# Thirteen of nineteen weight loads on ScalarE's queue, and a new order of calls, in a four-layer graph network kernel

## The chip, the cores and the metric

One Trainium2 chip; the kernel runs on 8 of its cores, with 8 of the 64 graphs on each and no exchange between cores. The metric is device time in microseconds of the slowest core, as the median of several runs. The kernel before takes 400.25 us (median of 3 runs, 399.84 to 401.17).

## The reference

64 graphs of 128 nodes with 384 features, each with its adjacency matrix `adj`. Four layers, and after each the layernorm of x plus what the layer gives:

```python
x = _layernorm(x + L0(x, adj))   # attention, 12 heads of 32, masked by adj, with + beta * adj
x = _layernorm(x + L1(x, adj))   # two steps: softmax(h h') * adj, then three linear maps by
                                 # upper triangle, diagonal and lower triangle, norm, relu
x = _layernorm(x + L2(x, adj))   # attention with 2 * adj added to the scores, then Wo
x = _layernorm(x + L3(x, adj))   # two steps: left and right scores, exp(u) * adj, linear, norm, relu
```

All in float32. There are 19 weight matrices of 384 x 384, numbered in the kernel as 0 to 2 (q, k, v of L0), 3 to 8 (left, self and right map of the two steps of L1), 9 to 12 (q, k, v, o of L2) and 13 to 18 (left, right and linear map of the two steps of L3).

## The kernel before, in words

The eight graphs of a core go in four pairs. An index `k` from 0 to 3 is a pair in L0 and L1, and `k` from 4 to 7 is the same four pairs in L2 and L3; `g` is 0 or 1 within the pair. So `head_scores(5, 1)` is the second graph of pair 1 in L2. Layers of different pairs overlap: while one pair is in L1, the next is still in L0, and from about 205 to 243 us the last pairs of L1 meet the first pairs of L2.

Each engine runs one hand-written list of calls in order (TensorE from L852, ScalarE from L1427, VectorE, GpSimd from L2894, and the sync engine's list, L514 to L592). Engines are joined by semaphores alone: each call waits for counts of others and then issues its instructions. Nothing is reordered at run time, so a call that waits holds up what stands behind it on its engine.

A product of float32 values is made of three matmuls: both factors are split in a high and a low part, and low x high, high x low and high x high are added up (`split_matmul`, L104 to L106). For a weight matrix m, `load_matrix(m)` brings it to one of two raw buffers (`raw_place`, L384), `split_high(m)` on ScalarE (L1244) writes the high part, and `split_low(m)` on VectorE (L1791) the low one. A raw buffer is free again when the low part before is done, so the load of m waits for `low_split` at m - 2 (L447 to L455). TensorE waits for the low part before its first product with m (`Weights.need`). Activations are split the same way (`x_high` on ScalarE, `x_low` on VectorE, and others).

Attention for one graph goes: `transpose_x`, `project_q`, `project_k`, `project_v` on TensorE; `q_out`, `k_out` on ScalarE and `v_out` on VectorE; `head_scores` (24 small matmuls, L666) into four PSUM banks; `score_max` on VectorE (L1839), which adds the mask, takes each row's maximum and frees the banks; `exponentials` on ScalarE (L1306). Then the probabilities must be turned, which is done in one of two ways. For half of the graphs TensorE transposes them (`transpose_probs`, L677, into the banks that the scores had). For the eight graphs of `BLOCK_GRAPHS` (L410) VectorE turns blocks of 32 x 32 (`turn_probs`, L1857), three DMAs write them to DRAM (`write_probs`, L503), and four read them back in the turned place (`read_probs`, L512). That is the exchange; the graphs are (2,1), (3,0), (3,1), (4,0), (4,1), (6,1), (7,0) and (7,1). In L2, GpSimd scales the probabilities ahead of it. `heads_product` (24 small matmuls, L695) needs the turned probabilities. In L2, `out_high` and `out_low` (L1885) split its result, and `project_out` multiplies with Wo. Each layernorm ends with `normalise(j)` on ScalarE; for L1's results (j from 8 on) the transposes of the next layer wait for it.

All large DMAs are issued by the sync engine's queue in the order of its list: x, `adj`, weights, the rows (biases, gains and shifts), the exchange, and at the end the stores. ScalarE issues three tiny rows at the start and no other DMA.

## Time and profile before

| | before |
|---|---|
| median of 3 runs | 400.25 us (399.84 to 401.17) |
| profiled execution | 399.04 us |
| its span, slowest of 8 cores | 397.3 us (cores: 395.4 to 397.3) |
| mean granted clock of TensorE, by core | 0.989 to 0.992 |
| TensorE busy | 374.4 us (94%) |
| VectorE (DVE) busy | 296.2 us (75%) |
| ScalarE (ACT) busy | 228.7 us (58%) |
| GpSimd (POOL) busy | 204.3 us (51%) |

The profile is one execution on the slowest core. PE is TensorE's matmuls and PEld its weight loads; SPq and ACTq are the DMA issues of the sync engine and of ScalarE. L666 is line 666 of the kernel. Times in a timeline are microseconds from the start of the span. Behind an arrow stands what ended a wait; "issue" is idle time for which the profile shows no releaser, which is also what a wait for a DMA to land looks like.

### The profile page before, as it was taken

The numbers are of one execution on the slowest core, as the hardware profiler recorded it, in microseconds if no ns is written. First come the engines' busy times: TensorE is split into PE (matmuls) and PEld (weight loads), VectorE is DVE, ScalarE is ACT, GpSimd is POOL, SyncE is SP. The second block draws the span as 40 slices with busy tenths as digits, with TensorE's granted clock in tenths as the row PEclk, the third lists the DMA queues.
The fourth block names the chain that finished last, engine by engine and source line by source line (L and its number), as shares of the span: only waits on it lengthen the run. The fifth ranks groups of instructions, "written<-read, shape, count | busy, mean of one in ns | idle before, by whom it ended". The sixth has DMA issues, their size and how long they took to land.

```text
span 397.3 us, 9216 instructions; the slowest of 8 cores (395.4 to 397.3 us)
## 1 busy us (share of the span) xinstructions
PE 374.4 (94%) x3089; PEld 344.0 (87%) x3089; DVE 296.2 (75%) x1071; ACT 228.7 (58%) x721; POOL 204.3 (51%) x303
## 2 busy tenths in 40 slices
PE   7989999999999989999999789999999999999980
PEld 6889989999988978999988688999899999998860
DVE  2453877778878877978999877987995575559686
ACT  3589989854518322424538786959673344354552
POOL 2402161352326564578657773381774291663985
PEclk9999999999999999999999999999999999999996
DMA  7997013142510670203044840334365000000012
GB/s 186 221 206 164 2 61 122 54 112 55 135 26 5 146 150 0 62 0 120 1 117 107 137 143 2 120 112 108 87 161 134 14 2 0 16 2 1 21 50 90
DMA packets 32085, 32.32 MB, mean 81 GB/s; under 512 B 1828, under 2 KB 32038, under 8 KB 32038
## 3 DMA queue, kind: packets, MB, share of 16 engines
q1 hardware_dynamic: 32032, 31.73, 31.3%
q8 instruction: 25, 0.41, 0.4%
q14 instruction: 22, 0.18, 0.2%
q10 hardware_dynamic: 6, 0.00, 0.0%
HBM read 23.86 MB, written 7.86 MB: 80 GB/s over the span
## 4 chain that ended last, share of the span: by engine, by line
PE 79%; ACT 6%; DVE 5%; POOL 4%; issue 3%; DMA 2%; SPq 1%; DVEq 0%; POOLq 0%; ACTq 0%
PE psum L104 20%; PE psum L105 19%; PE psum L106 19%; PE psum L773 5%; PE psum L666 3%; PE psum L743 3%; ACT probs L1306 3%; PE psum L735 3%; PE psum L695 2%; PE psum L677 2%; DMA raw<-in_L_gnn_Wk_dram 2%; PE psum L830 2%; DVE scores L1839 2%; PE psum L618 1%; POOL y_vareps L2828 1%
## 5 line engine op out<-in xcount | busy, mean ns | idle before, releaser
L1306 ACT ACTIVATE probs<-scores,neg_max 128x128 f32<-128x128 f32 x192 | 74.8, 396 | 11.8 <-DVE neg_max L1839 11.8
L104 PE MATMUL psum<-high,hT_low 128*128 128x384 f32 x192 | 68.8, 359 | 0.0
L105 PE MATMUL psum<-low,hT_high 128*128 128x384 f32 x192 | 64.8, 337 | 0.0
L106 PE MATMUL psum<-high,hT_high 128*128 128x384 f32 x192 | 64.7, 337 | 0.0
L1839 DVE CUSTOM_DVE_ANT_0 scores<-psum,edge_bias 128x128 f32<-128x128 f32 x192 | 42.7, 285 | 8.2 <-issue 5.1
L104 PE MATMUL psum<-xT_high,low 128*128 128x256 f32 x144 | 42.4, 294 | 1.1 <-DVE xT_low L1813 0.5
L104 PE MATMUL psum<-hT_high,low 128*128 128x256 f32 x144 | 41.6, 289 | 0.6 <-DVE hT_low L2021 0.6
L106 PE MATMUL psum<-xT_high,high 128*128 128x256 f32 x144 | 40.2, 279 | 0.0
L105 PE MATMUL psum<-xT_low,high 128*128 128x256 f32 x144 | 40.1, 279 | 0.0
L106 PE MATMUL psum<-hT_high,high 128*128 128x256 f32 x144 | 40.1, 279 | 0.0
L105 PE MATMUL psum<-hT_low,high 128*128 128x256 f32 x144 | 40.1, 278 | 0.0
L2828 POOL TENSOR_TENSOR y_vareps<-y_meanvar,ln_eps 128x1 f32<-128x1 f32 x32 | 8.9, 279 | 59.5 <-DVE y_meanvar L1925 59.5
L104 PEld LDWEIGHTS psum<-high,hT_low 128*128 128x128 f32 x192 | 36.1, 188 | 1.5 <-issue 0.4
L1306 ACT ACTIVATION_READ_ACCUMULATOR probs<-scores,neg_max 128x1 f32 x192 | 37.2, 194 | 0.0
L105 PEld LDWEIGHTS psum<-low,hT_high 128*128 128x128 f32 x192 | 36.1, 188 | 0.9
L2862 POOL TENSOR_TENSOR z<-z,gain 128x384 f32<-128x384 f32 x28 | 29.2, 1043 | 15.0 <-DVE z L2015 7.8
L106 PEld LDWEIGHTS psum<-high,hT_high 128*128 128x128 f32 x192 | 36.0, 187 | 0.0
L1337 ACT ACTIVATE x<-y,y_shift,y_rstd 128x384 f32<-128x384 f32 x30 | 20.9, 710 | 24.7 <-POOL y_shift L2835 24.6
L2810 POOL TENSOR_TENSOR probs<-probs,row_scale 128x512 f32<-128x512 f32 x24 | 24.5, 1042 | 14.1 <-DVE row_scale L1867 14.0
L1989 DVE TENSOR_TENSOR linear<-psum,bias 128x384 f32<-128x384 f32 x48 | 25.5, 548 | 6.9 <-PE psum L106 6.7
L2867 POOL TENSOR_TENSOR z<-z,shift 128x384 f32<-128x384 f32 x28 | 29.6, 1058 | 1.2
L104 PEld LDWEIGHTS psum<-xT_high,low 128*128 128x128 f32 x144 | 27.0, 188 | 3.0 <-DVE xT_low L1813 1.0
(160 smaller groups left out, 1090.3 us busy)
## 6 DMA issues: line engine op xcount, KB each, us to landing
between_dram<-probs SPq DMA_DIRECT2D x24, 256.0 KB, 2.6
scores<-between_dram SPq DMA_DIRECT2D x32, 192.0 KB, 4.0
out_dram<-x SPq DMA_DIRECT2D x8, 192.0 KB, 1.9
raw<-in_L_gnn_WsT_dram SPq DMA_DIRECT2D x2, 576.0 KB, 9.3
raw<-in_L_gnn_WlT_dram SPq DMA_DIRECT2D x2, 576.0 KB, 10.6
raw<-in_L_gnn_WrT_dram SPq DMA_DIRECT2D x2, 576.0 KB, 6.0
raw<-in_L_gnn_W_leftT_dram SPq DMA_DIRECT2D x2, 576.0 KB, 4.5
raw<-in_L_gnn_W_rightT_dram SPq DMA_DIRECT2D x2, 576.0 KB, 6.5
```

Source lines behind the costliest of these rows:

```text
L104: pe.matmul(out, sl, mh, start=(i == 0), stop=False)
L105: pe.matmul(out, sh, ml, start=False, stop=False)
L106: last = pe.matmul(out, sh, mh, start=False, stop=(i == n - 1))
L773: mm = pe.matmul(ps[:, bank, 0:D], core.delta_T[:, s, part, :], core.linear[:, s, r, :], start=(part == 0), stop=(part == 1))
L1306: ins = act.activation(out, src, ACT.Exp, scale=-1.0, bias=core.neg_max[:, g, pos:pos + 1], accum_out=core.row_sum[:, k % 2, g, pos:pos + 1])
L1337: act.activation(core.x[:, j % (2 * PAIRS), :], y_place(core, j), ACT.Identity, scale=core.y_rstd[:, g:g + 1], bias=core.y_shift[:, g:g + ...
L1839: dve.tensor_tensor_reduce(out=core.scores[:, g, pos, :], in0=ps[:, i, c * P:(c + 1) * P], in1=core.edge_bias[:, g, :], op0=ALU.add, op1=A ...
L1989: dve.tensor_tensor(core.linear[:, s, r, :], ps[:, bank_linear(k, s, g, r), 0:D], core.bias[:, s, r, :], ALU.add).then_inc(core.l1_lin_rea ...
L2810: pool.tensor_tensor(four, four, scales, ALU.mult).then_inc(core.probs_scaled, 1)
L2828: chain.done(pool.tensor_tensor(core.y_vareps[:, one], core.y_meanvar[:, g, 1:2], core.ln_eps[:, 0:1], ALU.add), ("vareps", j))
L2862: chain.done(pool.tensor_tensor(core.z[:, s, g, :], core.z[:, s, g, :], core.gain[:, s, :], ALU.mult), ("gain", k, s, g))
L2867: pool.tensor_tensor(core.z[:, s, g, :], core.z[:, s, g, :], core.shift[:, s, :], ALU.add).then_inc(core.z_ready[s], 1)
```

## The change

A helper holds the list of weight matrices, and ScalarE's program gets a `load_matrix` of its own, with the same wait. Matrices 6 to 18 are loaded by it, at thirteen places of ScalarE's list; 1 to 5 stay with the sync queue. The number, size and target of the loads are the same. On the sync queue the remaining loads change places: the output bias of L2 and matrix 3 come earlier, and the first rows of L3 and the second transposed adjacency now stand between two writes of exchange (4,0).

```diff
+def weight_matrices(a):
     mats = [a["L0_gnn_Wq"], a["L0_gnn_Wk"], a["L0_gnn_Wv"]]
...
 def scalar_program(act, core, a):
+    mats = weight_matrices(a)
...
+    def load_matrix(m):
+        act.wait_ge(core.low_split, m - 2)
+        place, loaded, _ = raw_place(core, m)
+        act.dma_start(place, mats[m].rearrange("(c p) n -> p c n", p=P)).then_inc(loaded, 16)
```

The sync engine's list:

```diff
     load_adj(1, 2, 8)
+    load_v_bias(1)
+    load_o_bias()
+    load_matrix(3)
+    load_rows1(0)
     load_adjT(0)
-    load_v_bias(1)
+    load_rows1(1)
     load_matrix(4)
-    load_matrix(3)
-    load_adjT(1)
-    load_rows1(0)
-    load_rows1(1)
     load_matrix(5)
-    load_matrix(7)
-    load_matrix(6)
     write_probs(2, 1, 0)
     write_probs(2, 1, 1)
     write_probs(2, 1, 2)
-    load_matrix(8)
     read_probs(2, 1)
...
     read_probs(3, 1)
-    load_matrix(10)
-    load_o_bias()
-    load_matrix(9)
-    load_matrix(11)
-    load_matrix(13)
-    load_matrix(12)
     write_probs(4, 0, 0)
     write_probs(4, 0, 1)
+    load_rows3(0)
+    load_adjT(1)
     write_probs(4, 0, 2)
     read_probs(4, 0)
...
     read_probs(4, 1)
-    load_rows3(0)
-    load_matrix(14)
     load_rows3(1)
-    load_matrix(16)
-    load_matrix(15)
-    load_matrix(17)
     write_probs(6, 1, 0)
...
     read_probs(7, 0)
-    load_matrix(18)
     write_probs(7, 1, 0)
```

On ScalarE the new loads stand, in this order: 6 between `q_out(2, 1)` and `q_out(2, 2)`; 7 behind `q_out(3, 2)`; 9 and then 8 around `relu(0, 0)`; 10 behind `heads_copy(2, 1)`; 11 between `split_high(9)` and `normalise(9)`; 12 behind `q_out(4, 1)`; 13 behind `normalise(11)`; 14 between `k_out(6, 1)` and `q_out(6, 2)`; 16 behind `x_high(7, 1)`; 15 behind `exponentials(6, 0, 2)`; 17 ahead of `m_high(4, 0, 1)`; 18 behind `m_high(4, 1, 0)`. For example:

```diff
     exponential(3, 0, 1)
+    split_high(9)
+    load_matrix(11)
     normalise(9)
-    split_high(9)
     split_high(10)
+    relu(2, 1)
```

The lists of TensorE, ScalarE, VectorE and GpSimd keep the same calls in a new order almost throughout; the calls themselves are unchanged. TensorE at the start, at `head_scores(2, 0)`, and at the hand-over from L1 to L2:

```diff
     head_scores(0, 1)
+    project_k(1, 0)
+    project_k(1, 1)
     transpose_probs(0, 0, 0)
+    project_q(1, 0)
+    project_q(1, 1)
     transpose_probs(0, 0, 1)
-    project_q(1, 0)
-    project_k(1, 0)
-    project_q(1, 1)
...
     heads_product(1, 0)
+    project_q(2, 2)
+    turn_heads(1, 0)
+    transpose_x(3, 0)
+    head_scores(2, 0)
...
     heads_product(4, 0)
     project_v(5, 0)
-    head_scores(5, 0)
+    project_v(5, 1)
     transpose_x(6, 0)
-    project_v(5, 1)
+    head_scores(5, 0)
+    project_out(4, 0)
     transpose_x(6, 1)
-    project_out(4, 0)
-    project_k(6, 0)
-    project_k(6, 1)
-    project_k(6, 2)
     heads_product(4, 1)
+    project_k(6, 0)
     head_scores(5, 1)
-    project_out(4, 1)
+    project_k(6, 1)
     project_q(6, 0)
     project_q(6, 1)
+    project_k(6, 2)
+    project_out(4, 1)
```

Further on TensorE, `scores3(5, 0, 0)` follows `left_right(5, 0, 2)` and `linear3(5, 0, 0)`; before, `linear3(5, 0, 1)`, `project_out(6, 1)` and `transpose_h(4, 1, 0)` stood between as well. `transpose_x(4, 1)` comes three groups of matmuls later. On VectorE, `split_low(3)` moves from behind `heads_inverse(1, 0)` to ahead of `heads_inverse(0, 1)`; `split_low(12)` moves from between `score_max(5, 0, 1)` and `score_max(5, 0, 2)` to between `score_max(4, 1, 3)` and `largest(4, 1)`; `v_out(4, 1)`, `centre(3, 1, 0)` and `masked_delta(3, 1, 1)` move from behind the maxima of (4,1) to ahead of `turn_probs(4, 0, 2)`, and so ahead of those maxima.

## Rows read from the trace of the kernel before

**Rows 1.** Page, part 1: busy us, share of the span, instructions of each engine

```profile
PE 374.4 (94%) x3089; PEld 344.0 (87%) x3089; DVE 296.2 (75%) x1071; ACT 228.7 (58%) x721; POOL 204.3 (51%) x303
```

**Rows 2.** Busy time by stage: stretch, length, engines' busy us, clock, DMA share, GB/s

```profile
12.00:55.00 43.00, 40.98 (x431) 38.08 (x429) 24.20 (x123) 36.55 (x130) 12.79 (x16) 1.00 0.60 138
55.00:205.00 150.00, 148.09 (x1086) 134.56 (x1084) 122.19 (x441) 72.80 (x244) 75.14 (x111) 1.00 0.27 70
205.00:243.00 38.00, 33.91 (x360) 30.42 (x360) 32.23 (x132) 29.44 (x105) 27.75 (x42) 1.00 0.50 116
243.00:370.00 127.00, 126.32 (x1060) 118.90 (x1058) 94.38 (x302) 73.23 (x216) 65.15 (x83) 1.00 0.22 59
370.00:397.30 27.30, 15.59 (x101) 13.13 (x101) 19.63 (x66) 11.46 (x22) 21.09 (x37) 0.86 0.16 59
```

**Rows 3.** Waits of PE: waiting line, releaser, us in total, times, longest

```profile
PE psum L666 <- DVE oT_low L1885: 2.2, 2, 1.7
...
PE psum L695 <- issue: 1.2, 1, 1.2
...
PE psum L677 <- DVE neg_max L1839: 1.0, 1, 1.0
```

**Rows 4.** Waits of the sync engine's queue, same columns

```profile
SPq L455 <- DVE low L1794: 106.3, 7, 26.2
SPq L503 <- DVE probs L1857: 105.5, 22, 20.3
```

**Rows 5.** Timeline of the sync queue: start, us, line, DMA, count

```profile
105.84 1.73 SPq L512 DMA_DIRECT2D scores<-between_dram  x4
...
133.66 2.19 SPq L512 DMA_DIRECT2D scores<-between_dram  x4
135.89 0.43 SPq L455 DMA_DIRECT2D raw<-in_L_gnn_WkT_dram  x1
136.37 0.48 SPq L458 DMA_DIRECT2D o_bias<-in_L_gnn_bo_dram  x1
136.89 0.67 SPq L455 DMA_DIRECT2D raw<-in_L_gnn_WqT_dram  x1
...
219.62 1.73 SPq L512 DMA_DIRECT2D scores<-between_dram  x4
```

**Rows 6.** DMA issues, fourth read of (3,1), (3,0), (4,1); KB, us to landing

```profile
scores<-between_dram SPq DMA_DIRECT2D x1, 192.0 KB, 6.6
...
scores<-between_dram SPq DMA_DIRECT2D x1, 192.0 KB, 4.5
...
scores<-between_dram SPq DMA_DIRECT2D x1, 192.0 KB, 5.1
```

**Rows 7.** Busy time ahead of heads_product(3, 1), columns as in rows 2

```profile
139.00:142.00 3.00, 1.89 (x12) 1.62 (x11) 2.98 (x11) 0.87 (x3) 2.84 (x5) 1.00 0.98 226
```

**Rows 8.** Timeline of PE at heads_product(3, 1); in brackets idle time before

```profile
142.11 0.86 PE L695 MATMUL psum<-scores,v 128*32 128x128 f32 x24 [1.22 <-issue]
```

**Rows 9.** Busy time early in the kernel, columns as in rows 2

```profile
20.00:40.00 20.00, 18.95 (x201) 17.36 (x199) 8.91 (x46) 18.60 (x65) 2.67 (x5) 1.00 0.84 183
40.00:62.00 22.00, 21.66 (x229) 19.95 (x228) 16.91 (x91) 19.94 (x73) 9.60 (x14) 1.00 0.09 29
```

**Rows 10.** Timeline of all engines: two high parts on ACT, the first low part

```profile
160.18 2.21 ACT L1250 ACTIVATE high<-raw 128x1152 fp32r<-128x1152 f32 x2
...
162.24 1.55 DVE L1794 TENSOR_TENSOR low<-raw,high 128x1152 fp32r<-128x1152 f32 x1
```

**Rows 11.** Timeline of PE at the hand-over from L1 to L2

```profile
221.10 0.55 PE L618 MATMUL psum<-ident,x 128*128 128x128 f32 x3 [1.26 <-DVE neg_max L1839]
...
223.57 0.39 PE L104 MATMUL psum<-xT_high,low 128*128 128x256 f32 x1 [0.35 <-DVE xT_low L1813]
...
226.83 0.86 PE L695 MATMUL psum<-scores,v 128*32 128x128 f32 x24
229.38 0.95 PE L666 MATMUL psum<-kT,qT 32*128 32x128 f32 x24 [1.68 <-DVE oT_low L1885]
```

More of the change, by code:

```diff
@@ L433, in y_place @@
     return (core.heads_out if j >= 8 * PAIRS - 2 else core.y)[:, j % 2, :]
+def weight_matrices(a):
+    mats = [a["L0_gnn_Wq"], a["L0_gnn_Wk"], a["L0_gnn_Wv"]]
+    mats += [a[f"L1_gnn_W{r}T"][s, :, :] for s in range(2) for r in "lsr"]
+    mats += [a[f"L2_gnn_W{r}T"] for r in "qkvo"]
+    mats += [a[f"L3_gnn_W_{r}T"][s, :, :] for s in range(2) for r in ("left", "right", "lin")]
+    return mats
 def load_and_store(sp, core, a, out):
@@ L1090, in tensor_program @@
     heads_product(5, 0)
+    project_v(6, 0)
     transpose_h(4, 0, 0)
+    head_scores(6, 0)
     transpose_h(4, 0, 1)
-    head_scores(6, 0)
     project_v(6, 1)
@@ L1105, in tensor_program @@
     project_k(7, 1)
+    project_k(7, 2)
     project_q(7, 0)
+    project_out(5, 1)
     project_q(7, 1)
     project_q(7, 2)
-    project_k(7, 2)
-    project_out(5, 1)
+    left_right(4, 0, 1)
     head_scores(7, 0)
-    left_right(4, 0, 1)
     left_right(4, 0, 2)
     linear3(4, 0, 0)
-    linear3(4, 0, 1)
     transpose_probs(6, 0, 0)
     transpose_probs(6, 0, 1)
+    transpose_probs(6, 0, 2)
     scores3(4, 0, 0)
-    transpose_probs(6, 0, 2)
+    linear3(4, 0, 1)
     scores3(4, 0, 1)
@@ L1523, in scalar_program @@
     exponentials(3, 0, 1)
+    split_high(8)
     normalise(4)
+    exponentials(3, 0, 2)
     heads_copy(2, 1)
-    exponentials(3, 0, 2)
+    load_matrix(10)
     h_out(2, 0, 0)
+    relu(0, 1)
     exponential(2, 0, 0)
-    relu(0, 1)
-    split_high(8)
+    exponential(0, 1, 0)
     h_out(0, 1, 1)
-    exponential(0, 1, 0)
     heads_copy(3, 0)
     normalise(5)
+    h_out(2, 0, 1)
+    normalise(6)
+    relu(1, 0)
     exponential(0, 1, 1)
-    normalise(6)
-    h_out(2, 0, 1)
     h_out(3, 0, 0)
-    relu(1, 0)
     exponentials(3, 1, 0)
@@ L1582, in scalar_program @@
     exponential(3, 1, 1)
+    x_high(5, 0)
     normalise(11)
-    x_high(5, 0)
+    load_matrix(13)
     x_high(5, 1)
+    split_high(12)
     exponentials(4, 1, 0)
@@ L1588, in scalar_program @@
     exponentials(4, 1, 2)
+    q_out(5, 0)
+    q_out(5, 1)
+    q_out(5, 2)
+    k_out(5, 0)
+    k_out(5, 1)
     normalise(12)
-    k_out(5, 0)
-    split_high(12)
-    k_out(5, 1)
     k_out(5, 2)
@@ L2249, in vector_program @@
-    masked_delta(1, 0, 1)
+    score_max(3, 0, 2)
+    masked_delta(1, 0, 0)
+    score_max(3, 0, 3)
+    linear_out(0, 1, 0, 0)
+    centre(0, 0, 1)
+    turn_probs(3, 0, 0)
+    v_out(3, 1)
+    denominator(1, 0, 0)
+    turn_probs(3, 0, 1)
+    linear_out(0, 1, 0, 1)
+    split_low(8)
+    heads_inverse(3, 0)
+    deltas(1, 0, 1)
+    turn_probs(3, 0, 2)
+    linear_out(1, 0, 1, 0)
+    heads(2, 1)
+    join(1, 0, 0)
+    maxima(2, 0, 0)
+    linear_out(0, 1, 0, 2)
+    linear_out(1, 0, 1, 1)
```

1138 lines of the change are left out of this document (560 added, 578 removed).

## Prediction

> **What bounds the kernel now.** I read the busy times first, then the same busy times cut into stages, then the waits of TensorE, and only then the queue that the change is about. TensorE is busy for 374.4 of 397.3 us, DVE for 296.2, ACT for 228.7 [rows 1]. By stages [rows 2] the reader is to see that TensorE has almost nothing left to gain in the two long stretches: 148.1 of 150 us from 55 to 205, and 126.3 of 127 from 243 to 370. The loss lies in three places: the first 55 us (2.0 in the 43 of the first row), the hand-over from the second graph layer to the third between 205 and 243 us (4.1 of 38), and the last 27.3 us (11.7). The waits name the same places [rows 3]: 2.2 us for `oT_low`, 1.2 us put down to "issue", 1.0 us for `neg_max` near the start. Without the tail the idle time is 2.0 + 1.9 + 4.1 + 0.7 = 8.7 us, and that is all that an order of calls can bring ahead of it; the matmuls themselves stay as many and as long.
>
> The sync queue looks much worse than it is. It waits 106.3 us for the low halves of weights and 105.5 us for turned probabilities [rows 4], but it is no engine that computes; such a wait costs only where a transfer then comes late. I looked for the places where TensorE waits for a landing, and found one. The read of graph (3,1) is issued from 133.66 to 135.85 us, four DMAs, and right behind it on the same queue come matrix 10, the output bias and matrix 9 [rows 5]. Its fourth DMA starts at about 135.4 and takes 6.6 us to land, at 142.0; the fourth of graph (3,0), with no weights near, takes 4.5 [rows 6]. In that stretch the DMA engines are 0.98 busy and TensorE works 1.89 of 3 us [rows 7]. `heads_product(3, 1)` starts at 142.11 after 1.22 us of idle time [rows 8]. The row calls it "issue" because the wait is for a DMA's semaphore; the bank that it needs was free by then.
>
> **The change part by part.** *Loads 6 to 18 leave SP.* Thirteen loads go to ACT, each as one DMA behind a wait for an earlier split. What matters at (3,1) is when they are issued. Matrix 10 now stands behind `heads_copy(2, 1)`, which is a graph and a half of attention before that read, matrix 9 before that, and the bias is loaded ahead of matrix 3. The read then has the DMA engines to itself: from the first issue at 133.66 the undisturbed pattern of (3,0), 105.84 to 111.6 or 5.8 us, gives 139.5, and TensorE comes to the product at 140.89. Saved: 1.2 us, the whole wait. The bounds are 1.2 and nothing; I take 1.2, since the undisturbed read would have 1.4 us to spare. SP's part of the write and read is unchanged, and nothing suggests that the writes before it gain: 22 of the 24 wait for DVE's turned probabilities [rows 4], which is not SP's doing.
>
> The row shows weights and exchange sharing all DMA engines [rows 7]. The Trainium skill, "DMA: Bandwidth & Descriptors", section "Issuing engines are not separate DMA queues", says that DMAs begun by different engines run on the same DMA engines and interleave, so that a second issuer saves only issue time. By that rule the other queue as such gives nothing, and if a load still fell into the read the sum below would lack its 1.2 us and come to 400.9; the 0.98 agrees with it.
>
> *What ACT pays.* A load costs an issue of 0.43 us on its queue [rows 5]; 13 x 0.43 = 5.6 us of ACT's time. From 55 to 205 and from 243 to 370 ACT is busy for 49% and 58% [rows 2], so ten of them cost nothing there. The cover is thin for three: matrix 6 between 40 and 62 us, where ACT is busy 19.9 of 22 [rows 9], and matrices 13 and 14 between 205 and 243, where it is busy 29.4 of 38 [rows 2]. Uncovered these would be 1.3 us; bounds 0 and 1.3. I take 0 for 13 and 14 and count 6 with the start, below.
>
> *What ACT now waits for.* The added wait holds everything behind it on ACT. The longest that I find is matrix 11: `split_high(9)` is now before the load and the load needs `split_low(9)`, which is DVE's. In the kernel before, ACT ends the first of two high parts at 160.18 + 1.1 = 161.3, and DVE makes its low half from 162.24 to 163.79 [rows 10]. Behind it on ACT stand `normalise(9)`, for which `transpose_x(4, 1)` waits, and `relu(2, 1)`. But the new order puts that transpose three matmul groups later. I take 0; the bound is 2.5 us (from 161.3 to 163.8). The loads 16 and 17 wait in the same way for low halves 14 and 15, with softmax of graph pair 6 behind them; there TensorE has work queued for several us, and I take 0, with the same bound.
>
> *The start.* `transpose_probs(0, 0, 0)` waits 1.0 us for a bank that score maxima free [rows 3]; the new order puts two projections there, which need only the low part of x of pair 1. But ACT is busy 18.6 of 20 us from 20 to 40 and 19.9 of 22 after [rows 9]; what TensorE gains it must then wait for exponentials. Against it, `head_scores(2, 0)` now follows `project_q(2, 2)` with only two short transposes between, and `q_out(2, 2)` stands behind the load of matrix 6. Bounds: 1.3 saved and 1.2 lost (0.43 for the load, and an estimate of 0.8 for one more ACT call ahead of it, half of a split in [rows 10]). I take 0.3 saved: the early `split_low(3)` no longer stands on DVE ahead of the statistics of graph 1.
>
> *The hand-over, 205 to 243 us.* The waits of TensorE here [rows 11] are 1.26 before `transpose_x(6, 1)`, 0.35 before `project_k(6, 0)`, 1.68 before `head_scores(5, 1)`, and less than 1 in the rest. The three `project_k(6, ...)` take 223.57 to 226.83, 3.3 us, and stand ahead of `heads_product(4, 1)`; the read of (4,1) lands at 220.92 + 5.1 = 226.0 [rows 5, 6], so they cover it. The new order puts all three behind that product. TensorE then comes to it up to 3.3 us sooner, 223.5, and the read lands no sooner than 225.4 (219.62 + the undisturbed 5.8): a new wait of about 2 us. It is given back in part: one `project_k` now stands where 1.68 us were idle. In the kernel before, `head_scores(5, 1)` starts 229.38 - 226.83 = 2.55 us after that product; after a product at 225.5 that gives 228.05, or -1.3, with two projections (2.2 us) still to be done: -1.3 + 2.2 = +0.9. `project_out(4, 0)` right behind `head_scores(5, 0)` must wait for the first two groups of maxima on the bank, but that wait lies within the one for the exchange. I take +0.9. Bounds: -4.1 (all waits of the stretch gone) and +3.3 (nothing given back).
>
> *The long stretches.* Some calls now stand closer to what they need, as `scores3(5, 0, 0)` with one `linear3` between it and `left_right(5, 0, 2)`. I take 0; bounds 0 and +0.8. The tail stays: its order on POOL is the same but for two calls, and it begins with `linear3(7, 1, 0)`.
>
> **Sum.** -1.2 (exchange) - 0.3 (start) + 0.9 (hand-over) = -0.6 us. The profiled execution took 399.04 us, 1.7 more than its span; with the change 398.4. The median of the runs is 400.25, 1.2 above that execution, so the forecast for the median is 399.65, about 399.7.
>
> **The rivals.** *The hand-over closes.* DVE's `split_low(12)`, as long as the low half in [rows 10], in the midst of the score maxima of pair 5, moves up; `project_v(5, 1)` ahead of `head_scores(5, 0)` lets `x_high(6, 0)` and `normalise(13)` go sooner. If exchange (4,1) also lands 2 us sooner, half of the 4.1 us goes: -1.5 - 2.2 = 396.5. Against it: DVE is busy 32.2 of 38 us there, and work only changes places.
>
> *The exchange of (4,1) becomes the bound (slower).* In the new order `v_out(4, 1)`, `centre(3, 1, 0)` and `masked_delta(3, 1, 1)` stand ahead of the maxima of (4,1) on DVE, and `split_low(12)` behind them ahead of `largest(4, 1)`. If the exponentials start about 1 us later (an estimate, from the 1.55 us of a low half [rows 10]), so does the read, and nothing is given back: -1.5 + 3.3 = 402.0, with 1 us more 403. It decides as soon as that read lands after 227 in the old count of time.
>
> *ACT becomes the bound (slower).* Three issues without cover (1.3) and one wait of 1 us or so for a low half in the hand-over: -0.6 + 2.3 = 402. For it speaks ACT's 20 to 62 us; against it, that the loads stand mostly where ACT is half idle.
>
> *The loads meet another exchange.* They are no longer in line with the reads, so a load may fall on one. Then the 1.2 us stays in another place: 400.9.
>
> **How the numbers follow.** Forecast 0.34, from 398.6 to 401.2; hand-over closes 0.29; exchange (4,1) 0.16; ACT 0.14; another exchange 0.07. About 0.3%, or 1.2 us, is what a measurement of this kernel can tell from no change. The forecast has 0.09 of its chance below 399.05, 0.22 within and 0.03 above; the second case (0.29) is faster, the third (0.16) slower, the fourth (0.14) slower but for 0.01, the last (0.07) the same: faster 0.38, same 0.22 + 0.01 + 0.07 = 0.30, slower 0.03 + 0.16 + 0.13 = 0.32. The range takes in the second case from 396.3 and the third up to 403.2.
>
> **What would show it.** Right: no idle time of TensorE before `heads_product(3, 1)`, its read landing some 5.8 us after the first issue; a new wait before `heads_product(4, 1)` of 1.5 to 2.5 us and less before `head_scores(5, 1)`; the stretches 55 to 205 and 243 to 370 with under 3 us idle together. Wrong: a long gap of ACT before `split_high` or `normalise` with DVE's `low` as releaser, TensorE idle in the long stretches, or a hand-over that has less than 3 us idle in all.

## The result and the profile after

The changed kernel takes 411.85 us (median of 4 runs, 410.56 to 413.24) where the kernel before took 400.04 beside it: a ratio of 1.0293, 95% interval 1.0252 to 1.0335. It is slower by 11.8 us. The forecast was 399.7, in a range from 396.3 to 403.2. The ratios here and below leave out executions in which the cores of a die show a lower granted clock than the others and end some per cent later.

Busy times of the changed kernel, the line that answers to [rows 1]:

```profile
PE 379.9 (93%) x3089; PEld 349.0 (85%) x3089; DVE 296.1 (72%) x1071; ACT 228.4 (56%) x721; POOL 202.1 (49%) x303
```

DVE and ACT work as long as before, to within 0.3 us. TensorE is busy for 5.5 us more with the same 3089 matmuls, and idle for 410.1 - 379.9 = 30.2 us where it was idle for 22.9. So there are two losses, waiting and slower work. Span and mean granted clock of three of the eight cores:

```profile
core 1: 410.1 us, clock 0.977
...
core 3: 409.5 us, clock 0.972
...
core 6: 402.2 us, clock 0.984
```

In the kernel before the cores ended within 2 us of one another; now they spread over 8, and the slowest sets the time. The waits of TensorE on the slowest core, columns as in [rows 3], are led by the product that reads the exchange (L688, L695 in the kernel before):

```profile
PE psum L688 <- DMA scores<-between_dram: 5.0, 1, 5.0
PE psum L688 <- issue: 3.7, 2, 2.4
PE psum L104 <- DVE xT_low L1825: 2.5, 2, 2.0
PE psum L104 <- DVE neg_max L1851: 1.7, 1, 1.7
```

The timeline of TensorE says which products these are: (3,0), (4,0), then `project_out(4, 0)` and `project_k(6, 0)` in the hand-over, and (7,1). The row of (3,1), [rows 8] before, is no longer among them: that product now starts without a wait.

```profile
115.75 0.52 PE L688 MATMUL psum<-scores,v 128*32 128x128 f32 x10 [1.33 <-issue]
...
220.52 1.50 PE L688 MATMUL psum<-scores,v 128*32 128x128 f32 x24 [4.99 <-DMA scores<-between_dram]
229.18 0.41 PE L104 MATMUL psum<-high,oT_low 128*128 128x384 f32 x1 [1.67 <-DVE neg_max L1851]
234.20 0.57 PE L104 MATMUL psum<-xT_high,low 128*128 128x256 f32 x1 [2.03 <-DVE xT_low L1825]
...
320.36 0.38 PE L688 MATMUL psum<-scores,v 128*32 128x128 f32 x5 [2.39 <-issue]
```

The largest wait leads to the sync queue's timeline. Behind the first two writes of (4,0) come the three rows of L3 and the transposed adjacency, 201.59 to 207.35 us, and only then the third write; the read is issued at 214.12, where the kernel before issues it at 206.28, right behind its writes.

```profile
198.30 3.17 SPq L509 DMA_DIRECT2D between_dram<-probs  x2
201.59 1.48 SPq L464 DMA_DIRECT2D bias<-in_L_gnn_b_lin_dram  x1
203.12 2.70 SPq L464 DMA_DIRECT2D gain<-in_L_gnn_ln_a_dram  x1
205.86 0.49 SPq L464 DMA_DIRECT2D shift<-in_L_gnn_ln_b_dram  x1
206.39 0.96 SPq L470 DMA_DIRECT2D edge<-in_adjT_dram  x1
207.39 0.52 SPq L509 DMA_DIRECT2D between_dram<-probs  x1
214.12 1.74 SPq L518 DMA_DIRECT2D scores<-between_dram  x4
```

The third write takes 6.7 us from issue to landing (KB, us), where the first takes 2.6:

```profile
between_dram<-probs SPq DMA_DIRECT2D x1, 256.0 KB, 6.7
```

ACT's queue has a load in three of the exchanges: matrix 10 between the writes of (3,0), the third of which is issued at 103.96 and then takes 5.2 us to land, where it takes 2.6 in the kernel before; matrix 13 in the writes of (4,0); matrix 18 at the read of (7,1), which lands 9.2 us after its first issue.

```profile
103.05 0.37 ACTq L1241 DMA_DIRECT2D raw<-in_L_gnn_WkT_dram  x1
...
202.79 0.38 ACTq L1241 DMA_DIRECT2D raw<-in_L_gnn_W_leftT_dram  x1
...
312.57 0.37 ACTq L1241 DMA_DIRECT2D raw<-in_L_gnn_W_linT_dram  x1
```

And the clock, in stretches of 2 us (length, TensorE busy, granted clock, DMA share, GB/s). Behind the wait for (4,0), and again behind the two waits that follow it, it falls to 0.50, the 1.2 GHz level, for some 3 us. In the kernel before it is 1.00 throughout that stretch [rows 2].

```profile
216.00:218.00 2.00, 0.00 (x0) 1.00 1.22 186
...
220.00:222.00 2.00, 1.48 (x25) 0.65 0.92 270
222.00:224.00 2.00, 2.00 (x8) 0.50 0.36 47
224.00:226.00 2.00, 2.00 (x13) 1.00 0.61 181
234.00:236.00 2.00, 1.80 (x8) 0.56 0.91 49
236.00:238.00 2.00, 2.00 (x28) 0.59 0.87 150
```

A count by places up to which TensorE has been given the same calls in both kernels (start of the product or call; before on its slowest core, after on its slowest core):

| | before | after | later by |
|---|---|---|---|
| `heads_product(3, 0)` | 113.68 | 115.75 | 2.1 |
| `heads_product(3, 1)` | 142.11 | 142.79 | 0.7 |
| `heads_product(4, 0)` | 214.27 | 220.52 | 6.3 |
| `heads_product(5, 1)` | 246.68 | 255.78 | 9.1 |
| `heads_product(7, 1)` | 307.88 | 320.36 | 12.5 |
| end of the span | 397.3 | 410.1 | 12.8 |

From (4,0) to (5,1) the waits of after, 1.67 + 2.03 = 3.7 us, are no more than those of before (3.8 [rows 11, and 0.51 later]). The added 2.8 us there are clock: between these two products TensorE is idle for 3.7 to 3.9 us on every core of the changed kernel, as in the kernel before, but busy for 31.5 us on the slowest core with calls that took 28.5. On core 7 the clock stays at 1.00 in that stretch, and the stretch takes 32.3 us, as before (32.4); on the slowest core it takes 35.3.

### The profile page after: what moved, and what is told of

Read it like the earlier page. It is cut to its first block, busy times and chain, and to the rows that moved or that the text cites. A ratio compares the mean times of both kernels' runs of the same rounds, so it can differ in the third digit from the quotient of the medians.

```text
span 410.1 us, 9216 instructions; the slowest of 8 cores (402.2 to 410.1 us)
## 1 busy us (share of the span) xinstructions
PE 379.9 (93%) x3089; PEld 349.0 (85%) x3089; DVE 296.1 (72%) x1071; ACT 228.4 (56%) x721; POOL 202.1 (49%) x303
## 4 chain that ended last, share of the span: by engine, by line
PE 78%; DVE 5%; issue 5%; DMA 4%; POOL 4%; SPq 2%; ACT 1%; DVEq 0%; POOLq 0%
PE psum L104 20%; PE psum L105 19%; PE psum L106 18%; PE psum L766 4%; PE psum L659 3%; PE psum L736 3%; PE psum L688 3%; PE psum L670 3%; PE psum L728 2%; DMA between_dram<-probs 2%; PE psum L823 2%; DMA x<-in_x_dram 1%; DMA scores<-between_dram 1%; SPq L464 1%; PE psum L611 1%
## 5 line engine op out<-in xcount | busy, mean ns | idle before, releaser
L1305 ACT ACTIVATE probs<-scores,neg_max 128x128 f32<-128x128 f32 x192 | 74.4, 395 | 10.1 <-DVE neg_max L1851 10.1
L104 PE MATMUL psum<-xT_high,low 128*128 128x256 f32 x144 | 43.7, 304 | 2.7 <-DVE xT_low L1825 2.5
L105 PE MATMUL psum<-xT_low,high 128*128 128x256 f32 x144 | 41.2, 286 | 0.0
L106 PE MATMUL psum<-xT_high,high 128*128 128x256 f32 x144 | 41.2, 286 | 0.0
L2874 POOL TENSOR_TENSOR z<-z,gain 128x384 f32<-128x384 f32 x28 | 29.6, 1061 | 19.0 <-ACT z L1422 9.7
L2857 POOL TENSOR_TENSOR hT_low<-hT,hT_high 128x384 fp32r<-128x384 f32 x16 | 16.2, 1010 | 36.4 <-ACT hT_high L1348 36.4
L104 PEld LDWEIGHTS psum<-xT_high,low 128*128 128x128 f32 x144 | 28.1, 195 | 4.5 <-DVE xT_low L1825 2.9
L104 PEld LDWEIGHTS psum<-hT_high,low 128*128 128x128 f32 x144 | 27.0, 188 | 2.6 <-DVE hT_low L2033 1.0
```

The lines of the kernel that those rows point to most:

```text
L104: pe.matmul(out, sl, mh, start=(i == 0), stop=False)
L105: pe.matmul(out, sh, ml, start=False, stop=False)
L106: last = pe.matmul(out, sh, mh, start=False, stop=(i == n - 1))
L1305: ins = act.activation(out, src, ACT.Exp, scale=-1.0, bias=core.neg_max[:, g, pos:pos + 1], accum_out=core.row_sum[:, k % 2, g, pos:pos + 1])
L2857: pool.tensor_tensor(core.hT_low[:, s, :, tok], core.hT[:, s, g, :, :], core.hT_high[:, s, :, tok].bitcast(F32), ALU.subtract).then_inc(co ...
L2874: chain.done(pool.tensor_tensor(core.z[:, s, g, :], core.z[:, s, g, :], core.gain[:, s, :], ALU.mult), ("gain", k, s, g))
```

## Experiments

The expectations number the theories: 1, transfers stand in the way of an exchange; 2, the new order of calls is slow by itself; 3, ScalarE's issues and waits for the loads cost; 4, 4b and 5, where in the hand-over the order loses; 6, two queues share the DMA engines where one queue serves in order; 7, a wait is paid twice, by the clock behind it; 8, it is the moment of a load and not its queue. Ratios are to the kernel before, run beside each; its time is close to 400 us, so 0.0025 is 1 us.

**Transfers in the changed kernel.** rows_behind:

```diff
     write_probs(4, 0, 1)
-    load_rows3(0)
-    load_adjT(1)
     write_probs(4, 0, 2)
...
     read_probs(4, 1)
+    load_rows3(0)
+    load_adjT(1)
```

> The changed kernel with only two entries of the sync list moved: the first rows of L3 and the second transposed adjacency go behind the read of (4,1). Theory 1 (transfers stand in the way of the exchange of (4,0)): the last write of (4,0), issued at 207.4 and landed at 214.1 in the changed kernel, lands within some 2 to 3 us of DVE's turn at 206.4 to 207.1, the wait of 5.0 us before heads_product(4, 0) goes, and with it the granted clock of 0.65 and 0.50 behind it; 403 to 406, from 411.85. Theory 2 (the new order of calls is slow by itself) and theory 3 (the thirteen issues and waits on ACT are): the time stays within 2 us of 411.85, as other waits come in its place.

Measured: 406.41 us, ratio 1.0166 (1.0132 to 1.0201). The third write of (4,0) lands 2.5 to 2.7 us after its issue on all cores, and no core waits more than 0.5 us before that product. On the slowest core the third write and the read now stand close together:

```profile
209.12 0.51 SPq L509 DMA_DIRECT2D between_dram<-probs  x1
211.69 1.73 SPq L518 DMA_DIRECT2D scores<-between_dram  x4
```

Matrix 13 is still issued between the writes here, some 4.3 us ahead of the third, so it was not what held that write up. So some 5 us of the 11.8 were this one place on the sync queue, which stands in the diff above and which the prediction did not price. Theories 2 and 3 do not explain that part.

clear, on top of rows_behind, on ACT's list:

```diff
     heads_copy(2, 1)
-    load_matrix(10)
...
     heads_copy(3, 0)
+    load_matrix(10)
...
     exponentials(4, 0, 0)
+    load_matrix(13)
...
     normalise(11)
-    load_matrix(13)
...
     exponentials(7, 0, 1)
+    load_matrix(18)
...
     m_high(4, 1, 0)
-    load_matrix(18)
```

> As rows_behind, and three loads on ACT moved off the exchanges that they met in the changed kernel: matrix 10 (issued at 103.1, exchange (3,0) from 99 to 115.7) behind heads_copy(3, 0); matrix 13 (202.8, exchange (4,0)) behind exponentials(4, 0, 0); matrix 18 (312.6, read of (7,1) from 311.1 to 320.3) behind exponentials(7, 0, 1). Theory 1: the reads of (3,0) and (7,1) land 5.8 us or so after their first issue instead of 6.5 and 9.3, the waits of 1.3 and 2.4 us before their products go; 2.5 to 4 us below rows_behind, so 399.5 to 403. Theories 2 and 3: no more than 1 us below rows_behind.

Measured: 407.64 us, ratio 1.0196 (1.0158 to 1.0233): no gain over rows_behind. The waits before (3,0) and (7,1) did go, on all cores, and the reads land in 5.4 to 6.4 us. But the slowest core lost its time elsewhere. On it ACT waits 4.8 us at the start for matrix 4, which the new sync list puts behind the rows of L1 (it lands at 44.5 us there, at 35 to 44 on the cores of the changed kernel, at 23 to 30 on those of the kernel before); and all cores wait 1.2 to 3.9 us before `heads_product(4, 1)`. The median core ends at 400.2 us where it ends at 402.8 in rows_behind (one profile each), so the repair is seen there and not in the slowest. A time that is the slowest of eight cores does not add up from single repairs.

**The new order of calls alone.** order_alone is the changed kernel with the thirteen loads and the whole list of the sync queue as before:

```diff
 def load_and_store(sp, core, a, out):
...
+    load_matrix(7)
+    load_matrix(6)
     write_probs(2, 1, 0)
...
 def scalar_program(act, core, a):
...
     q_out(2, 1)
-    load_matrix(6)
     q_out(2, 2)
```

> The new order of calls on TensorE, ACT, DVE and GpSimd, but all loads on the sync queue, whose list is that of the kernel before. Theory 1: the order costs only what the hand-over from L1 to L2 costs (some 1.7 us before project_out(4, 0) and 2.0 before project_k(6, 0), as in the changed kernel, against 3.3 in the kernel before), so 399 to 403. Theory 2: most of the 11.8 us is here, 408 to 412. Theory 3: about the time before, 399 to 401.

Measured: ratio 1.0145 (1.0082 to 1.0207, from two runs), some 5.8 us. The order is a second loss that needs neither ACT's queue nor the rows. Over the eight cores `heads_product(4, 1)` waits 1.1 to 4.1 us, where in the kernel before it waits 0 to 0.5, since three projections stood ahead of it. The cores split: the one that waits 1.1 us ends at 397.2, as in the kernel before, those with 2.8 or more at 400.7 to 402.5. On the slowest core (the wait, and the granted clock behind it, columns as above):

```profile
228.40 0.99 PE L701 MATMUL psum<-scores,v 128*32 128x128 f32 x16 [2.82 <-DMA scores<-between_dram]
230.00:235.00 5.00, 5.00 (x51) 0.80 1.00 219
```

From `heads_product(4, 0)` to `heads_product(5, 1)` the cores take 32.7 to 36.9 us (32.3 to 32.7 before). TensorE is idle in that stretch for 2.9 to 5.8 us, 4.5 on the mean, where it was idle for 3.7 to 4.0; it is busy for 29.6 to 31.3 us with calls that took 28.5 to 28.7. So the waits grew by 0.6 us on the mean, and the clock took 1 to 2.8 us more on each core. From there to `heads_product(7, 1)` all eight cores lose another 0.7 to 0.9 us.

Two attempts to tie this to TensorE's fragment. order_hand puts the old fragment (removed lines of the hand-over in the diff above) into order_alone; hand_only puts the new fragment into the kernel before:

```diff
     heads_product(4, 0)
     project_v(5, 0)
-    head_scores(5, 0)
+    project_v(5, 1)
     transpose_x(6, 0)
-    project_v(5, 1)
-    transpose_x(6, 1)
+    head_scores(5, 0)
     project_out(4, 0)
-    project_k(6, 0)
-    project_k(6, 1)
-    project_k(6, 2)
+    transpose_x(6, 1)
     heads_product(4, 1)
...
```

> As order_alone (new order of calls, all loads on the sync queue in the list of before), with one fragment of TensorE's list put back to that of before: from heads_product(4, 0) to project_q(6, 1), so the three project_k(6, ...) stand ahead of heads_product(4, 1) again. Theory 4 (what order_alone loses, it loses because the product of (4,1) now comes before its read has landed): the waits of 1.1 to 2.8 us before heads_product(4, 1) and the clock of 0.91 to 0.96 in the hand-over go, and the slowest core falls from 402.5 to 398 to 400; time 400 to 402. Theory 5 (DVE and GpSimd turn (4,0) and (4,1) some 2 to 3 us later in the new order, and that bounds the stretch whatever TensorE does first): the idle time goes to project_out(4, 0) and head_scores(5, 1), and the time stays at 404 to 406.

Measured: 407.05 us, ratio 1.0190 (1.0149 to 1.0231), not better than order_alone. The wait before the product goes, but `head_scores(5, 0)`, `transpose_x(6, 1)`, `project_k(6, 0)` and `head_scores(5, 1)` now wait 1.0, 1.3, 2.5 and 1.3 us. Theory 4's 400 to 402 is missed, though it is not refuted, as other waits came in place of the one removed. Theory 5 is nearer, but it had named `project_out(4, 0)`, which does not wait, and 404 to 406. What the waits show is that TensorE's old fragment does not fit the new lists of DVE and ACT.

> The kernel before with one fragment of TensorE's list in the new order: heads_product(4, 0) to project_k(6, 2) and project_out(4, 1), so that the three project_k(6, ...) come behind heads_product(4, 1). The term on record for this is +0.9 us: a wait of some 2 us before heads_product(4, 1), given back in part before head_scores(5, 1). Theory 7 adds the clock: where the wait before the product is 3 us or more the granted clock falls behind it, so +2.5 to +4 us, 402.5 to 404.

Measured: 409.93 us, ratio 1.0209 (1.0175 to 1.0243), 8 us and not 0.9 or 2.5 to 4. TensorE's timeline on the slowest core, with the waits in brackets:

```profile
221.57 0.69 PE L104 MATMUL psum<-high,oT_low 128*128 128x384 f32 x1 [2.91 <-DVE low L1794]
226.97 0.86 PE L695 MATMUL psum<-scores,v 128*32 128x128 f32 x24 [1.89 <-DVE neg_max L1839]
232.04 1.24 PE L666 MATMUL psum<-kT,qT 32*128 32x128 f32 x16 [2.14 <-DVE oT_low L1885]
```

`project_out(4, 0)` needs matrix 12, and its low half stands, in DVE's old list, between the maxima of (5,0); the sum in the prediction had counted neither this wait nor a lower clock. The clock of that stretch:

```profile
222.00:224.00 2.00, 2.00 (x8) 0.50 1.29 183
228.00:230.00 2.00, 1.90 (x9) 0.50 1.01 141
230.00:232.00 2.00, 0.00 (x0) 0.50 0.89 286
232.00:234.00 2.00, 1.96 (x25) 0.50 1.01 151
234.00:236.00 2.00, 2.00 (x11) 0.50 0.28 84
```

It is at 0.50 for most of 222 to 236 us. From `heads_product(4, 0)` to `heads_product(5, 1)` this core takes 42.6 us and the slowest core before 32.4, 10.2 less. TensorE is idle for 8.7 us of it (3.9 before), 4.7 more; it is busy for 33.9 us with calls that took 28.5, and these 5.4 us are clock.

Next the new order was split in time, all engines together, loads on the sync queue. In old_to_248 the calls that began before 248 us in the profile of before stand in the old order and the rest in the new one; in old_from_140 the calls from before 140 us are new and the rest old. On TensorE, for example, old_to_248 against order_alone:

```diff
     heads_product(4, 0)
     project_v(5, 0)
-    project_v(5, 1)
+    head_scores(5, 0)
     transpose_x(6, 0)
-    head_scores(5, 0)
-    project_out(4, 0)
+    project_v(5, 1)
     transpose_x(6, 1)
+    project_out(4, 0)
...
```

> All loads on the sync queue in the list of before. On TensorE, ACT, DVE and GpSimd every call that began before 248 us in the profile of before stands in the old order, so start and hand-over are old; what follows is in the new order. Theory 4b (what the new order loses by itself, it loses in the hand-over from L1 to L2, all engines together): about the kernel before, ratio 0.997 to 1.004. Theory 2 (the new order is slower throughout): 1.006 or more.

> The complement: every call that began before 140 us in the profile of before stands in the new order, what follows in the old one, the hand-over included; all loads on the sync queue in the list of before. Theory 4b: about the kernel before, ratio 0.997 to 1.004, where the new order throughout (order_alone) had 1.0145. If the new start is what costs: 1.006 or more, with the idle time before 140 us.

Measured: 1.0037 (1.0014 to 1.0060) and 1.0028 (1.0008 to 1.0049). Each is within what was expected of theory 4b, and 1 to 1.5 us slower than before. In old_to_248 all eight cores lose 0.8 to 0.9 us from `heads_product(5, 1)` to `heads_product(7, 1)`, as in order_alone. What both leave out of the new order is 140 to 248 us. By difference that leaves some 3 of the 5.8 us of order_alone to this stretch, if the parts add up; the traces of order_alone say the same more directly, with up to 4.4 us more between `heads_product(4, 0)` and `heads_product(5, 1)`. Which call of that stretch does it was not separated.

after_busy asks for the clock alone, in `heads_product` of the changed kernel, where the wait for the exchange also moves behind the wait for the bank:

```diff
+        if (k, g) == (4, 0):
+            for _ in range(18):
+                pe.transpose(ps[:, bank, 0:P], ident[:, :], ident[:, :])
         if by_blocks(k, g):
             pe.wait_ge(core.probs_moved[g], 16 * KB * in_blocks(k, g, 2))
```

> The changed kernel with 18 transposes of the identity (some 2.9 us of TensorE) put between the wait for its bank and the wait for the exchange in heads_product(4, 0); the product writes over them. The read lands when it lands, so they cost nothing where the wait is longer than 2.9 us. Theory 7 (a wait of this length is paid twice, since the granted clock falls to 0.5 behind it): the clock from 220 to 224 stays at 1.00 and the time falls by 1.5 to 3 us, to 409 to 410.5. Against it (the wait alone is the loss): 411.5 to 413.

Measured: 412.42 us beside 401.31 for the kernel before, ratio 1.0235 (1.0187 to 1.0282), which overlaps that of the changed kernel; the time alone does not settle it, and on the slowest core 4.5 us of waiting were left behind the transposes, so the clock fell there all the same. Core 0 shows the mechanism. In the changed kernel it waits 4.1 us for that product (length, TensorE busy, clock, DMA share, GB/s):

```profile
218.00:220.00 2.00, 1.18 (x24) 0.77 1.15 339
220.00:222.00 2.00, 2.00 (x10) 0.50 0.30 51
```

In after_busy the transposes take 2.2 us (2.9 were said), 1.4 us are left behind them, and the same stretch:

```profile
218.00:220.00 2.00, 2.00 (x26) 1.00 0.58 162
220.00:222.00 2.00, 2.00 (x14) 1.00 0.22 25
```

The other cores agree. On cores 0, 2, 3 and 4 of after_busy 1.4 to 2.3 us are left, and the clock does not fall at that product; on cores 1, 5, 6 and 7, with 3.4 to 4.5 left, it does. In the changed kernel it falls there on the five cores that wait 3.2 to 5.4 us, and not on the three that wait 1.7 to 2.9. But the four cores are not spared for good: on core 0 the clock falls to 0.50 from 225.0 to 228.4 us, behind the next wait, 1.67 us, and on the other three from 230 to 231 us on. So theory 7 holds for the one wait, and no gain in time is shown.

**The loads on ACT alone.** queue_alone is the kernel before with loads 6 to 18 on ACT at about the old times; its place that matters:

```diff
     h_out(1, 1, 1)
+    load_matrix(10)
+    load_matrix(9)
     relu(2, 0)
```

> The kernel before, its order of calls kept, with loads 6 to 18 issued on ACT at about the times at which the sync queue issued them (so matrices 10 and 9 still meet the read of (3,1)). Theory 1: the issuing queue as such is worth nothing, 399.5 to 401, the wait of 1.2 us before heads_product(3, 1) is still there. Theory 2: the same. Theory 3: 13 issues of 0.4 us and the waits for low halves show, 403 or more.

Measured: 408.53 us, ratio 1.0229 (1.0166 to 1.0291), against what theory 1 expected and in the range of theory 3. The traces name another cause. On all eight cores the read of (3,1) takes 10.1 to 12.2 us from its first issue to its landing (6.4 to 8.5 in the kernel before), and the slowest core waits 5.1 us; the windows behind it have the clock at 0.50 and 0.67:

```profile
146.83 1.08 PE L688 MATMUL psum<-scores,v 128*32 128x128 f32 x16 [5.13 <-issue]
```

```profile
142.00:146.00 4.00, 0.00 (x0) 0.97 0.77 166
146.00:150.00 4.00, 3.17 (x32) 0.50 0.04 9
150.00:154.00 4.00, 4.00 (x17) 0.67 0.01 4
```

One exchange hit by two loads of 576 KB, issued at the moment of the read's first part, is enough for most of it. Three more kernels move one load after another off a read: act_clear (10 and 9 behind `heads_copy(3, 0)`, the output bias behind the rows of L1), act_off_all (18 behind `exponentials(7, 0, 2)` as well), act_off_14 (14 behind `normalise(15)` as well):

```diff
     heads_copy(3, 0)
+    load_matrix(10)
+    load_matrix(9)
...
-    load_matrix(10)
-    load_matrix(9)
     relu(2, 0)
...
-    load_matrix(14)
     exponentials(5, 0, 1)
...
     normalise(15)
+    load_matrix(14)
...
     exponentials(7, 0, 2)
+    load_matrix(18)
...
     exponentials(7, 1, 1)
-    load_matrix(18)
```

> As queue_alone (order of before, loads 6 to 18 on ACT), with matrices 10 and 9 moved behind heads_copy(3, 0), so that they land before exchange (3,1) begins, and the output bias behind the rows of L1. Theory 1: queue_alone lost its 6 to 8 us at that one read, which landed 12.2 us after its first issue and not 8.3, with a wait of 5.1 us and a lower granted clock behind it; here the read lands in some 5.8 us, there is no wait before heads_product(3, 1), and the time is 398.5 to 400.5. Theory 3: ACT's issues and waits cost, 402 or more.

> As act_clear (order of before, loads 6 to 18 on ACT), with matrix 18 also moved off the exchange that it met there: from behind exponentials(7, 1, 1), where the read of (7,0) took 7.8 to 10.3 us, to behind exponentials(7, 0, 2). Theory 1: ACT as the issuer costs nothing; the read of (7,0) lands in 6 us, the waits of up to 2.6 us before heads_product(7, 0) go, and the ratio to the kernel before is 0.996 to 1.001. Theory 3: the ratio stays at 1.005.

> As act_off_all (order of before, loads 6 to 18 on ACT), with matrix 14 moved from behind exponentials(5, 0, 0), where it was issued 3 us into the read of (4,1) and that read took 10.3 us on one core, to behind normalise(15). No load now falls on a read. Theory 1: ACT as the issuer costs nothing, ratio 0.996 to 1.001, no wait over 2 us before any heads_product on any core. Theory 3: 1.003 or more.

Measured: 1.0052 (1.0031 to 1.0073), 1.0031 (1.0001 to 1.0061), 1.0005 (0.9978 to 1.0032). The first two missed theory 1's numbers, and their traces say why: in act_clear the read of (7,0) took 7.8 to 10.3 us, in act_off_all that of (4,1) took 10.3 on one core, each with a load in it. With none left, thirteen loads on ACT cost nothing that can be told from no change. Theory 3 falls for these places of the loads.

**The queue or the moment.** Four kernels move matrix 18 alone in the kernel before, all near the read of (7,1): act18 and act18_late on ACT, sp18 and sp18_ahead on the sync queue.

```diff
     normalise(21)
+    load_matrix(18)
     m_high(4, 1, 0)
     m_high(4, 1, 1)
```

That is act18; act18_late has the added line behind `m_high(4, 1, 1)`. On the sync queue, sp18 and then sp18_ahead:

```diff
     read_probs(7, 1)
+    load_matrix(18)
```

```diff
+    sp.wait_ge(core.probs_written[1], 16 * CH * in_blocks(7, 1, 2))
+    load_matrix(18)
     read_probs(7, 1)
```

> The kernel before, with one load moved: matrix 18 on ACT behind normalise(21), when the read of (7,1) has just been issued by the sync queue. Theory 6 (transfers of two queues share the DMA engines, while one queue's are served in order): the read of (7,1) lands 8 to 10 us after its first issue, not 5.7, and heads_product(7, 1) waits 2 us or more. Against it (a load has the same price whoever issues it): 6 to 8 us, as the read of (7,0) in the kernel before, with this load right behind it on the same queue, took 6.5.

> The counterpart of act18: the kernel before with matrix 18 on the sync queue as in before, but right behind the read of (7,1), so that it is issued at about the time at which act18 issued it on ACT. Theory 6 (one queue's transfers are served in order, two queues share): the read of (7,1) lands in 5.6 to 7.5 us after its first issue on all cores, against 7.5 to 9.8 in act18, and heads_product(7, 1) waits less than 1 us. Against it: 8 to 10 us as in act18.

The first two seemed to bear out theory 6: 7.5 to 9.8 us with a median of 8.6 in act18, 5.7 to 7.8 with 6.7 in sp18. But the issues on core 5 are not at one moment. act18:

```profile
299.64 0.44 ACTq L1253 DMA_DIRECT2D raw<-in_L_gnn_W_linT_dram  x1
299.81 1.76 SPq L518 DMA_DIRECT2D scores<-between_dram  x4
```

sp18:

```profile
300.25 1.73 SPq L512 DMA_DIRECT2D scores<-between_dram  x4
302.02 0.44 SPq L455 DMA_DIRECT2D raw<-in_L_gnn_W_linT_dram  x1
```

So the other two crossed queue and moment:

> As act18, with matrix 18 one place later on ACT, behind m_high(4, 1, 1), so that it is issued some 1.7 us after the first issue of the read of (7,1), as in sp18 (1.8 us after). In act18 it was issued 0.2 us ahead of the read, so act18 and sp18 differ in the moment too. Theory 6 (one queue serves in order, two queues share): the read lands later than in sp18 (5.7 to 7.8 us over the cores, median 6.7), median 8 us or more. Theory 8 (it is the moment, not the queue): as sp18, median 6 to 7 us.

> As sp18, with matrix 18 on the sync queue right ahead of the read of (7,1), behind a wait for the same writes, so that it is issued 0.4 us ahead of the read's first part. Theory 6: the read stands behind the whole load and lands as late as in act18 or later, 9 to 11 us after its own first issue. Theory 8: as act18, 7.5 to 9.8 us, median 8.6. A median under 7 us speaks against both.

act18_late:

```profile
299.25 1.73 SPq L518 DMA_DIRECT2D scores<-between_dram  x4
300.94 0.40 ACTq L1253 DMA_DIRECT2D raw<-in_L_gnn_W_linT_dram  x1
```

sp18_ahead:

```profile
301.79 0.40 SPq L455 DMA_DIRECT2D raw<-in_L_gnn_W_linT_dram  x1
302.23 1.90 SPq L512 DMA_DIRECT2D scores<-between_dram  x4
```

| matrix 18 issued | on ACT | on the sync queue |
|---|---|---|
| 0.1 to 0.4 us ahead of the read | act18: 7.5 to 9.8, median 8.6 | sp18_ahead: 7.2 to 9.4, median 8.2 |
| 1.5 to 1.8 us behind its first issue | act18_late: 6.3 to 8.6, median 6.9 | sp18: 5.7 to 7.8, median 6.7 |

Us from the first issue of the read to its landing, over the eight cores of one profile each. The rows differ by 1.5 to 1.7 us, the columns by 0.2 to 0.4. In the kernel before, without a load there, the same read lands after 5.6 to 6.3. The cores of one run differ by 2 us and more, so the columns are not told apart. Theory 6 falls, theory 8 stands: the queue hardly matters, the moment does.

**All repairs together, and the edit at (3,1) alone.** all_undone is clear with TensorE's old fragment and, at the start of the sync list, matrices 4 and 3 ahead of the rows of L1:

```diff
+    load_adjT(0)
     load_v_bias(1)
-    load_o_bias()
+    load_matrix(4)
     load_matrix(3)
     load_rows1(0)
-    load_adjT(0)
     load_rows1(1)
-    load_matrix(4)
+    load_o_bias()
```

> As clear (new order of calls, loads on ACT but off the exchanges, rows of L3 behind the read of (4,1)), with the same fragment of TensorE's list put back, and the start of the sync list too: matrices 4 and 3 ahead of the rows of L1, the output bias behind them. Theory 1 with theory 4: nothing is left that stands in the way of an exchange, of the product of (4,1) or of split_high(4); 399.5 to 402 and no core over 400 in its span. If ACT's thirteen issues or the rest of the new order cost more than that (theories 2 and 3), 404 or more.

Measured: 405.46 us, ratio 1.0146 (1.0100 to 1.0191), a miss. No core waits for matrix 4 any more, and the cores lie within 2.6 us again. What is left is the hand-over: the waits are those of order_hand, and its ratio is much that of order_alone. order_hand has the same order with all loads on the sync queue and is not faster (1.0190), so the thirteen loads on ACT are not seen to cost anything in the new order either.

sp_moved keeps everything as before but the loads that met the read of (3,1):

```diff
     load_rows1(1)
+    load_o_bias()
...
     read_probs(3, 0)
+    load_matrix(10)
+    load_matrix(9)
...
     read_probs(3, 1)
-    load_matrix(10)
-    load_o_bias()
-    load_matrix(9)
```

> The kernel before, all loads on the sync queue and its order of calls kept; only matrices 10 and 9 move from behind the read of (3,1) to behind the read of (3,0), and the output bias to behind the rows of L1. Theory 1: the wait before heads_product(3, 1) (1.3 to 1.6 us on the cores that had it) goes, the read of (3,1) lands in 5.5 to 6.5 us instead of 6.4 to 8.5, nothing else changes: 1.0 to 1.5 us below the kernel before, ratio 0.9965 to 0.998. Against it: the slowest core has the same wait in another place, or the read of (3,0) now meets the two loads; ratio 1.000.

Measured: ratio 0.9982 (0.9957 to 1.0007). The wait before `heads_product(3, 1)` is gone on all eight cores; the read lands in 5.9 to 6.9 us, where 5.5 to 6.5 was expected. In time that is 0.7 us where 1.0 to 1.5 was expected, and no change is not excluded: a gain is not shown. It is the only kernel here with a ratio below 1, and it needs neither ACT's queue nor a new order.

## Why the prediction was wrong

*What bounds the kernel: right, with one step too many.* TensorE has little to gain and waits of 8.7 us ahead of the tail. Read the other way round, that row also said that almost any new delay would show in full; the range did not draw this. And "the matmuls themselves stay as many and as long" failed: they stay as many, but take 379.9 us where they took 374.4, as the granted clock falls behind the new waits. No term of the sum held the clock.

*-1.2 at (3,1): right in mechanism.* In the changed kernel the read lands in 5.4 to 6.1 us on all cores and the product does not wait. sp_moved gives that edit alone, with 0.7 us and no change not excluded.

*The rows of L3 and the transposed adjacency on the sync queue: the step that failed most.* The prediction names them nowhere in its sum, though they had been moved ahead of a write of an exchange. It wrote, of (3,1), that SP's part of the write and read is unchanged, and looked at what each load leaves, not at what it is now ahead of. In its place rows_behind showed some 5 us: 0.0127 of the ratio.

*"The loads meet another exchange", 0.07 and 400.9.* It came true: loads fell on three exchanges, and at (3,0) and (7,1) the waits went with the loads (clear). The chance was too low, as the loads' new moments were never set against the exchanges' times; and the price was that of the wait removed (1.2), while one load issued just ahead of a read lets it land 2 to 3 us later and two loads 4 to 6 (queue_alone, 10.1 to 12.2), with the clock behind.

*The other queue as such gives nothing: right.* The rule taken from the Trainium skill, "DMA: Bandwidth & Descriptors", section "Issuing engines are not separate DMA queues", is that DMAs started by different engines run on the same DMA engines and interleave. The crossed runs agree: with the same load at the same moment the read lands after nearly the same time on either queue (6.9 and 6.7 us, 8.6 and 8.2). What was not drawn from it: a load that no longer stands in the sync list has its moment set by ACT's calls, and nothing keeps it off a read.

*ACT pays nothing: right for TensorE.* act_off_14 has 1.0005, and of TensorE's waits on the slowest core of the changed kernel none is for ACT. The waits of ACT themselves were mis-sized: it waits 3.6 us at load 11 on all cores, where the bound was 2.5, and 1.2 at load 17. The rival "ACT becomes the bound" did not come.

*The hand-over, +0.9 with bounds -4.1 and +3.3: the second step that failed.* The new wait before the product of (4,1), about 2 us, is there in order_alone (1.1 to 4.1). In the changed kernel (4,0) is so late that only three cores wait there, 0.6 to 1.5 us, and the slowest does not. The wait of `project_out(4, 0)` for the maxima was put at nothing, as lying within that for the exchange; it is 1.7 us on all cores of both kernels, and comes ahead of it. Taken together the waits of order_alone grew by 0.6 us on the mean, near the +0.9. What the sum lacked was the clock behind them, 1 to 2.8 us on each core, and the spread of the cores: the stretch from (4,0) to (5,1) takes up to 4.4 us more. The rival "the exchange of (4,1) becomes the bound", 0.16 and 402.0, is the nearest to it. Which call makes the cores differ stays open.

*The long stretches, 0 with bounds 0 and +0.8: at the upper bound.* Behind `heads_product(5, 1)` order_alone and old_to_248 lose 0.7 to 0.9 us on every core.

*The start, -0.3: not seen.* On the slowest core TensorE is at `heads_product(3, 0)` 0.7 us later than before, its wait there left out. The risk was on the sync list: matrix 4 behind the rows of L1, for which four cores wait, one of them 3.1 us.

The rows (0.0127) and the new order (0.0145) make 0.0272 of the 0.0293. That is not a proof that nothing else is lost, as repairs did not add up here.

## What to carry to other kernels

Take the list of every queue, and write behind each moved entry what it is now ahead of, and when that is due; the entries that the title of a change doesn't name count as much. Set the moment of every load against the exchanges that must land in time: here a load of 576 KB right behind a read delayed it by some 1 us, one right ahead of it by 2 to 3, from whichever queue. And price a wait of TensorE with the lower clock that may follow it, on the core where the wait is longest and not on the mean.

## What was not expected of the hardware

The granted clock in the middle of a busy kernel: 1.00 behind the waits of up to 1.7 us that the kernel before has, on all its cores; 0.50 for some 3 us behind a wait of 5.0 us, and for most of 14 us where three waits of 1.9 to 2.9 us follow one another (hand_only). The length of one wait does not settle it: in order_alone TensorE waits 1.7 us before `project_out(4, 0)` on every core, and the clock falls to 0.50 right behind it on cores 0, 1, 2 and 7 and stays at 1.00 on the other four. Work that computes nothing can keep it up (after_busy, at the product of (4,0) on four cores).

And a row of 192 KB that is spread over all partitions lands about as late as a matrix of three times its size, when they are in flight together: in the changed kernel the three rows of L3 landed 7.2 to 8.5 us after their issue and the transposed adjacency, 128 KB, after 7.0, with matrix 13, 576 KB and issued beside them, at 8.4 and the third write of (4,0) behind them all.
